# Unused TensorE products in more places, and expert weights of two layers loaded one module earlier

**Trace summary.** How to read it: one execution, slowest core, us unless ns; L and a number is a source line. 1 busy time by engine, 2 the same in 40 slices (tenths; PEclk the granted TensorE clock), 3 DMA queues, 4 the chain that set the end, 5 groups by cost and what they waited for, 6 DMA issues and landing times. The chain is left out here.

```text
span 2344.4 us, 74565 instructions
## 1 busy us (share of the span) xinstructions
PE 2208.2 (94%) x29893; PEld 1906.2 (81%) x29893; DVE 1632.0 (70%) x3699; ACT 1477.5 (63%) x3173; POOL 413.8 (18%) x356
## 2 busy tenths in 40 slices
PE   7999999988999999999787999999987999999978
PEld 6888888877788888878676888888876888888868
DVE  6788777535777777777564778777736777778632
ACT  3666667634788787878533576776743776676611
POOL 3221212002121212120002222122102222222000
PEclk8999999998999999999898899999999999999979
DMA  7667777375444443532125776777615777777345
GB/s 146 117 126 131 131 131 116 51 233 149 104 122 112 111 121 103 134 97 69 48 100 152 130 126 121 125 128 128 97 52 125 135 131 130 131 118 129 53 138 178
DMA packets 152483, 280.01 MB, mean 119 GB/s; under 512 B 32829, under 2 KB 72078, under 8 KB 152218
## 3 DMA queue, kind: packets, MB, share of 16 engines
q1 hardware_dynamic: 148842, 272.18, 56.2%
q10 hardware_dynamic: 3376, 4.03, 0.6%
HBM read 120.94 MB, written 0.33 MB: 52 GB/s over the span
## 5 line engine op out<-in xcount | busy, mean ns | idle before, releaser
L559 DVE CUSTOM_DVE_ANT_0 L1x_p_s<-L1x_p_s,L1x_mask,L1x_neg_max 128x512 f32<-128x512 f32 (+1 forms) x400 | 288.6, 742 | 57.2 <-PE L1x_p_s L320 55.1
L1232 DVE TENSOR_REDUCE L0x_tops<-L0x_m_bank 128x1 f32<-128x448 f32 x448 | 262.5, 618 | 84.4 <-PE L0x_m_bank L968 82.2
L1232 DVE TENSOR_REDUCE L2x_tops<-L2x_m_bank 128x1 f32<-128x448 f32 x448 | 262.4, 618 | 83.3 <-PE L2x_m_bank L968 80.9
L1232 DVE TENSOR_REDUCE L3x_tops<-L3x_m_bank 128x1 f32<-128x448 f32 x448 | 262.6, 619 | 82.9 <-PE L3x_m_bank L968 80.8
L452 ACT ACTIVATE L1x_prob<-L1x_p_s,L1x_neg_max 128x512 f32<-128x512 f32 (+1 forms) x400 | 274.5, 686 | 68.7 <-DVE L1x_neg_max L559 66.2
L1130 ACT ACTIVATE L2x_prob<-L2x_s_bank 128x512 f32<-128x512 f32 x448 | 220.4, 548 | 91.4 <-PE L2x_s_bank L981 85.5
L1130 ACT ACTIVATE L0x_prob<-L0x_s_bank 128x512 f32<-128x512 f32 x448 | 220.4, 548 | 90.3 <-PE L0x_s_bank L981 84.4
L1130 ACT ACTIVATE L3x_prob<-L3x_s_bank 128x512 f32<-128x512 f32 x448 | 220.4, 549 | 87.3 <-PE L3x_s_bank L981 81.4
L329 PE MATMUL L1x_p_t<-net_ident,L1x_prob 128*128 128x128 f32 x1568 | 240.4, 274 | 13.6 <-ACT L1x_probT L174 11.4
L329 PEld LDWEIGHTS L1x_p_t<-net_ident,L1x_prob 128*128 128x128 f32 x1568 | 192.7, 141 | 57.0 <-ACT L1x_probT L174 23.5
L320 PE MATMUL L1x_p_s<-L1x_k_stack,L1x_q_stack 96*128 96x512 f32 (+1 forms) x400 | 182.2, 457 | 1.9 <-DVE L1x_q_stack L542 1.9
(11 more groups left out here) (811 smaller groups left out, 5497.6 us busy)
## 6 DMA issues: line engine op xcount, KB each, us to landing
L0x_k_stack<-L0x_kT SPq DMA_DIRECT2D x333, 112.0 KB, 4.0
L2x_k_stack<-L2x_kT SPq DMA_DIRECT2D x333, 112.0 KB, 4.1
L3x_k_stack<-L3x_kT SPq DMA_DIRECT2D x333, 112.0 KB, 4.0
L1x_k_stack<-L1x_kT SPq DMA_DIRECT2D x288, 128.0 KB, 2.4
L3f_w<-in_L_ffn_w SPq DMA_DIRECT2D x16, 1024.0 KB, 7.6
L0f_w<-in_L_ffn_w SPq DMA_DIRECT2D x48, 256.0 KB, 5.9
L1x_ctx<-in_ctxT SPq DMA_DIRECT2D x24, 512.0 KB, 4.1
L0x_ctx<-in_ctxT SPq DMA_DIRECT2D x13, 896.0 KB, 5.8
```

The lines of the kernel that those rows point to most:

```text
L559: e.tensor_tensor_reduce(s, s, mask[:, odd, 0:nk], -1.0, neg_max[:, 1 - odd, h:h + 1], ALU.add, ALU.min, neg_max[:, odd, h:h + 1]).then_in ...
L1232: e.tensor_reduce(tops[:, b % 2, h, half:half + 1], m_bank[n % RING][:, 0:HALF], AX, ALU.max).then_inc(sem("m_free"), 1)
```

**Starting point.**

| | before |
|---|---|
| time, median of 3 runs (lowest to highest) | 2343.04 us (2330.57 to 2351.71) |
| the profiled execution: its time / its span | 2346.17 / 2344.4 us |
| mean granted TensorE clock | 0.969 |
| busy: PE / DVE / ACT / POOL | 94% / 70% / 63% / 18% |
| 0 to 90 us (start of layer 0): PE busy, clock | 76.15 us, 0.92 |
| 480 to 600 us (L0 attention and experts, start of L1) | 108.11 us, 0.91 |
| 700 to 1140 us (L1 cross attention) | 421.31 us, 0.99 |
| 1140 to 1320 us (L1 attention and experts, start of L2) | 153.30 us, 0.87 |
| 1300 to 1310 us (in the first block of L2 cross attention) | 9.95 us, 0.50 |
| 1740 to 1820 us (L2 attention and FFN, start of L3) | 60.99 us, 0.89 |
| 1820 to 2230 us (L3 cross attention) | 405.74 us, 1.00 |
| 2230 to 2344 us (L3 attention and experts) | 93.10 us, 0.88 |

**Task.**

```python
x = x + xattn(layernorm(x), ctx)     # 16 heads, 12544 keys; layers 0, 1, 3 with masks
x = x + attn(layernorm(x))           # L0, L2: one head; L1: delta rule with convolutions; L3: window of 32
x = x + ffn(layernorm(x))            # L0: 16 experts; L1: top 2 of 8 experts; L2: rounded FFN; L3: nearest of 8 experts
...
# L1 ffn: every expert is computed, the weights of the top two are kept
h = gelu(ln(einsum('td,edh->teh', x, w1) + b1))      # w1 [8, 256, 512]
y = einsum('teh,ehd->ted', h, w2) + b2               # w2 [8, 512, 256]
# L3 ffn: every expert is computed, the one with the largest affinity is kept
h = relu(einsum('etd,efd->etf', xn, w1) + b1)        # w1 [8, 1024, 256]
y = x + einsum('etf,edf->etd', h, w2) + b2           # w2 [8, 256, 1024]
```

**Modification.**

`keep_busy` gets larger counts at the start of every module (4 to 10 in the small ones, 4 to 16 and 4 to 18 in cross attention, 14 to 30 in window attention), and new calls stand at waits inside modules and at the ends of some. In the cross attention of layers 0, 2 and 3 six pairs of unused products are added at step `g == 5` of the first block. The expert weights of layers 1 and 3 get tiles that are allocated before the attention module in front, and their loads are issued on that module's SyncE queue behind its own weights: all eight experts in layer 1, four of eight in layer 3, where the ring of four is replaced by tiles for all eight and the last four are loaded at the module's start without waits.

```diff
--- before.py
+++ after.py
@@ -277,7 +277,7 @@
 
         @block.tensor
         def _(e):
-            keep_busy(e, p_oT, ident, 4)
+            keep_busy(e, p_oT, ident, 16)
             e.wait_ge(sem("normed"), 1)
             for c in range(DC):
                 i = e.transpose(p_t[0][:, c * P:(c + 1) * P], xn[:, c * P:(c + 1) * P], ident[:])
@@ -407,12 +407,15 @@
             over_blocks(e, body)
             for step in range(HX, HX + DRAIN):
                 behind(LAST, LAST % 2, step)
+                keep_busy(e, p_s[0], ident, 4)
 
             if has_wo:
+                keep_busy(e, p_s[0], ident, 8)
                 e.wait_ge(sem("o_final"), 1)
                 for c in range(DC):
                     i = e.transpose(p_t[0][:, c * P:(c + 1) * P], o[:, c * P:(c + 1) * P], ident[:])
                 i.then_inc(sem("o2_turned"), 1)
+                keep_busy(e, p_s[0], ident, 4)
                 e.wait_ge(sem("o2T_copied"), 1)
                 e.wait_ge(sem("out_weights"), 48)
                 for c in range(DC):
@@ -950,11 +953,11 @@
                         if k == len(y) - 1:
                             mm.then_inc(sem("pair_y_made" if turn else "half_y_made"), 1)
 
-            def unused_pairs(n):
+            def unused_pairs(n, banks=p_proj):
                 for _ in range(n):
                     for r in range(2):
-                        e.matmul(p_proj[r][:, 0:HALF], wk_part[half_rows(r), HIGH, 0, 0:P],
-                                 ctx_part[half_rows(r), 0, HIGH, 0, 0:HALF], start=True, stop=True)
+                        rows = wk_part[half_rows(r)].rearrange("p a c n -> p (a c n)")
+                        e.matmul(banks[r][:, 0:HALF], rows[:, 0:P], rows[:, 0:HALF], start=True, stop=True)
 
             def maxima(g, r):
                 b, j, half = g // WAVES, g // 4 % 4, g % 4 // 2
@@ -1024,7 +1027,7 @@
                     mm = e.transpose(m_bank[n % RING][:, j * P:(j + 1) * P], oT[:, j * P:(j + 1) * P], ident[:])
                 mm.then_inc(sem("m_made"), 1)
 
-            keep_busy(e, p_proj[1], ident, 4)
+            keep_busy(e, p_proj[1], ident, 18)
             e.wait_ge(sem("normed"), 1)
             for c in range(DC):
                 mm = e.transpose(s_bank[0][:, c * P:(c + 1) * P], xn[:, c * P:(c + 1) * P], ident[:])
@@ -1082,6 +1085,8 @@
                 elif wave == 1 and g // WAVES == NB and g % WAVES == O_WAVE:
                     keep_busy(e, p_proj[1], ident, 3)
                     turn_out(NB - 1)
+                if g == 5:
+                    unused_pairs(6, (s_bank[0], s_bank[2]))
                 if wave == 2 and pair:
                     project_round(*pair, 0, 0)
                 if wave == 3 and pair:
@@ -1089,8 +1094,8 @@
                 if wave == 0 and pair:
                     project_round(*pair, 1, 1)
 
+            keep_busy(e, p_proj[1], ident, 12)
             if has_wo:
-                keep_busy(e, p_proj[1], ident, 12)
                 e.wait_ge(sem("o_final"), 1)
                 for c in range(DC):
                     mm = e.transpose(s_bank[0][:, c * P:(c + 1) * P], o[:, c * P:(c + 1) * P], ident[:])
@@ -1419,7 +1424,7 @@
 
         @block.tensor
         def _(e):
-            keep_busy(e, p_o, ident, 4)
+            keep_busy(e, p_o, ident, 10)
             e.wait_ge(sem("ln_normed"), 1)
             turn_chunks(e, ident, p_x, xn).then_inc(sem("xn_turned"), 1)
             keep_busy(e, p_o, ident, 6)
@@ -1538,7 +1543,7 @@
 
         @block.tensor
         def _(e):
-            keep_busy(e, p_y[1], ident, 4)
+            keep_busy(e, p_y[1], ident, 10)
             e.wait_ge(sem("ln_normed"), 1)
             turn_chunks(e, ident, p_w, xn).then_inc(sem("xn_turned"), 1)
             keep_busy(e, p_y[1], ident, 3)
@@ -1640,17 +1645,33 @@
 
 
 
-def top_two_experts(nc, st, name, w):
-    m = Module(nc, name)
+class TopTwoWeights(Module):
+
+    E, H = 8, 512
+
+    def __init__(self, nc, name, w):
+        super().__init__(nc, name)
+        self.w = w
+        self.w1 = self.sb("w1", [P, self.E, DC, self.H])
+        self.w2 = self.sb("w2", [P, self.E, self.H // P, D])
+
+    def load_early(self, e):
+        for x_ in range(self.E):
+            e.dma_start(self.w1[:, x_], chunked(self.w["w1"][x_])).then_inc(self.sem(f"w1_loaded_{x_}"), 16)
+        for x_ in range(self.E):
+            e.dma_start(self.w2[:, x_], chunked(self.w["w2"][x_])).then_inc(self.sem(f"w2_loaded_{x_}"), 16)
+
+
+def top_two_experts(nc, st, m):
+    w = m.w
     sb, ps, sem = m.sb, m.ps, m.sem
     x, ident = st["x"], st["ident"]
-    E, H = 8, 512
+    E, H = m.E, m.H
     HC = H // P
     scratch, scratch2 = norm_scratch(m, "ln"), norm_scratch(m, "out")
     xn, xnT = sb("xn", [P, D]), sb("xnT", [P, DC, P])
     gate = sb("gate", [P, DC, E])
-    w1 = sb("w1", [P, E, DC, H])
-    w2 = sb("w2", [P, E, HC, D])
+    w1, w2 = m.w1, m.w2
     b1 = sb("b1", [P, E, H])
     g1, b1n = sb("g1", [P, E, HC]), sb("b1n", [P, E, HC])
     b2 = sb("b2", [E, D])
@@ -1671,10 +1692,6 @@
         @block.sync
         def _(e):
             e.dma_start(gate[:], chunked(w["gate"])).then_inc(sem("gate_loaded"), 16)
-            for x_ in range(E):
-                e.dma_start(w1[:, x_], chunked(w["w1"][x_])).then_inc(sem(f"w1_loaded_{x_}"), 16)
-            for x_ in range(E):
-                e.dma_start(w2[:, x_], chunked(w["w2"][x_])).then_inc(sem(f"w2_loaded_{x_}"), 16)
 
         @block.gpsimd
         def _(e):
@@ -1704,8 +1721,10 @@
             e.wait_ge(sem("small_weights"), 80)
             e.wait_ge(sem("weighted"), 1)
             e.transpose(p_x[0:E, 0:P], weight[:], ident[:]).then_inc(sem("weight_turned"), 1)
+            keep_busy(e, p_y[1], ident, 12)
             e.wait_ge(sem("weightT_copied"), 1)
             e.matmul(p_g[:, 0:D], weightT[:], b2[:], start=True, stop=True).then_inc(sem("b2_made"), 1)
+            keep_busy(e, p_y[1], ident, 7)
 
             def second(x_):
                 e.wait_ge(sem("activated"), x_ + 1)
@@ -1719,9 +1738,12 @@
                 if x_ >= 2:
                     e.wait_ge(sem("activated"), x_ - 1)
                 turn_chunks(e, ident, p_t[x_ % 2], h[:, x_], HC).then_inc(sem("h_turned"), 1)
+                if x_ == 1:
+                    keep_busy(e, p_y[1], ident, 9)
                 if x_ >= 1:
                     second(x_ - 1)
             second(E - 1)
+            keep_busy(e, p_x, ident, 20)
 
         @block.scalar
         def _(e):
@@ -1818,7 +1840,7 @@
 DIAG_AT = (0, 8, 16, 28, 40, 52, 62)
 
 
-def delta_rule_attention(nc, st, name, w):
+def delta_rule_attention(nc, st, name, w, load_next):
     m = Module(nc, name)
     sb, ps, sem = m.sb, m.ps, m.sem
     x, ident = st["x"], st["ident"]
@@ -1894,6 +1916,7 @@
                 e.dma_start(t, src).then_inc(sem("loop_weights"), 16)
             for t, src in last_loads:
                 e.dma_start(t, src).then_inc(sem("weights"), 16)
+            load_next(e)
 
         @block.gpsimd
         def _(e):
@@ -1912,7 +1935,7 @@
                                  start=j == 0, stop=j == TAPS[2] - 1)
                 return t
 
-            keep_busy(e, bank[7], ident, 4)
+            keep_busy(e, bank[7], ident, 10)
             e.wait_ge(sem("ln_normed"), 1)
             turn_chunks(e, ident, bank[0], xn).then_inc(sem("xn_turned"), 1)
             e.wait_ge(sem("xnT_copied"), 1)
@@ -2366,11 +2389,11 @@
                     for k in range(DC):
                         i = e.matmul(p_h[pair][:, n * P:(n + 1) * P], w1[:, k, f], xnT[:, k, :], start=k == 0, stop=k == DC - 1)
                 i.then_inc(sem("h_made"), 1)
-            keep_busy(e, p_x, ident, 12)
+            keep_busy(e, p_x, ident, 24)
             e.wait_ge(sem("w2_loaded"), 32)
             for half in range(2):
                 if half:
-                    keep_busy(e, p_x, ident, 8)
+                    keep_busy(e, p_x, ident, 20)
                 e.wait_ge(sem("h_done"), half + 1)
                 for fc in range(half * 4, half * 4 + 4):
                     e.matmul(p_o[:, 0:D], hT[:, fc, :], w2[:, fc, :], start=fc == 0, stop=False)
@@ -2441,7 +2464,7 @@
 
 
 
-def window_attention(nc, st, name, w):
+def window_attention(nc, st, name, w, load_next):
     m = Module(nc, name)
     sb, ps, sem = m.sb, m.ps, m.sem
     x, ident = st["x"], st["ident"]
@@ -2470,10 +2493,11 @@
         def _(e):
             for t, src in loads:
                 e.dma_start(t[:], src).then_inc(sem("weights"), 16)
+            load_next(e)
 
         @block.tensor
         def _(e):
-            keep_busy(e, p_o, ident, 14)
+            keep_busy(e, p_o, ident, 30)
             e.wait_ge(sem("affine"), 1)
             turn_chunks(e, ident, p_x, xa).then_inc(sem("xa_turned"), 1)
             e.wait_ge(sem("xaT_copied"), 1)
@@ -2488,7 +2512,7 @@
                 i = e.matmul(p_s[h % 2][:, (h // 2) * P:(h // 2 + 1) * P], qkT[r, h // 2, :], qkT[r, 2 + h // 2, :],
                              start=True, stop=True)
```

(78 more changed lines are left out.)

**Estimate beforehand.** Short chains of VectorE, ScalarE, DMA and TensorE were taken to bound the joints in turn, clock deficits of about 64 us capping the clock's return. Gains of 32 us less costs left 21 to 24 us off: 2320 us, range 2295 to 2345.

**Outcome.** Run time stayed within half a per cent, down by 0.47%.

| | before | after |
|---|---|---|
| time, median of 20 runs each (lowest to highest) | 2343.06 us (2330.57 to 2357.46) | 2330.64 us (2320.95 to 2339.53) |
| ratio, 95% interval | | 0.9953 (0.9937 to 0.9969) |
| span of the profiled execution | 2344.4 us | 2327.3 us |
| mean granted TensorE clock | 0.969 | 0.990 |
| PE busy | 2208.2 us | 2226.4 us |

The kernel became 12 us faster (0.5%), where 23 us were forecast. The windows of the trace after, the counterparts of the earlier trace rows: the first two are the same stretch of layer 2's first block, the third is the joints from 1132 us on, the fourth layer 2's cross attention. Behind the length stand the busy us of TensorE's products, its weight loads, VectorE, ScalarE and GpSimd, then the granted clock, the DMA share and GB/s.

The account below looks back on a forecast made before the run.

Parts of the forecast that it names:

- 32 us of gains: Whole kernel: clock kept up in first blocks, experts and joints, plus DMA waits removed by early weights, sum 32 us.
- 8 to 11 us of costs: Module heads and ends: eight small heads 4 us, three cross attentions 2 us each, module ends another us.
- the clock's worth in the small modules: Joints between cross attentions: 6 us in layer 3's experts and neighbours, 4 us layer 1's other joints, 8 us layers 0 and 2.
- products at module ends cost another us: Ends of modules: the unused products added there were claimed to lose about one us.
- The first blocks, 10 us by the clock: Layer 2's first block, TensorE full at clock 0.50 for about 10 us: products in front return about 5 us, same in layer 0.
- The heads, forecast as a cost of 8 us or more: Module starts: six more products overrun by 0.7 us, eight heads cost 4 us; three cross attentions lose 2 us each.
- The weights: Experts: early weights remove DMA waits, about 2.4 us in layer 1 and 1.85 us in layer 3.
- the bound: Whole kernel: all deficits of TensorE's clock add up to about 64 us, the most the clock can return.

**Why the prediction was wrong.**

**Forecast and outcome.** The forecast was 23 us faster, 2320 us, as 32 us of gains less 8 to 11 us of costs; measured were 12 us, 2330.64 us, ratio 0.9953. The direction was right and the size half. The main cause of the measured gain lies in the small modules between the cross attentions: in the mean of two profiles of each kernel they came out 10.5 us shorter, with new products that keep TensorE's clock up (mean 0.969 before, 0.990 after) and expert weights that no longer arrive late. Each part is needed: without the new products inside and at the ends of the small modules the kernel lost 8 us, with late weights 7 us, and with the module heads (the unused products at each module's start) short again the ratio was 0.9998. That the products work through the clock, and not by moving instructions in time, is argued and not shown. The cross attentions nearly cancelled: layer 0's came out 8 us and layer 2's 3 us shorter, layer 1's 5 us and layer 3's 7 us longer.

**The steps that failed most: the clock's worth in the small modules, and "products at module ends cost another us".** For a clock that stays up the forecast set 6 us in layer 3's experts and their neighbours, 4 us in layer 1's other joints and 8 us in those of layers 0 and 2, the last two as plain estimates. The small modules of layers 0 and 2 came out 2 us shorter instead of about 6 after the cost of their heads. Layer 3's attention and experts gave 4 us instead of 7: early weights alone, with the clock still at 0.91, brought the experts to 74.0 us, and with all new products they took 74.5 and 72.7 us. Layer 1's cross attention became 5 us longer instead of 1. These three make 11 us, about the distance between forecast and outcome (the profiles give 9 us in all, the timed runs 12). The rest came out even by luck: layer 0's cross attention gave 5 us more than forecast, layer 3's 5 us less.

**The module ends.** Forty products, four at each of ten drain steps of layer 1's cross attention (the steps behind its last block), stand in its tail between real products that waited only 0.52 and 0.82 us. They stretched the tail from 5.7 to 12.2 us; the module took 599.6 and 599.4 us with them and 592.8 and 593.3 us without. The term was mis-sized by a factor of about six: the count of products (8.8 us at 0.22 us each) had not been set against the idle time in the rows. In the total the 6 us are not resolved: ratios 0.9953 and 0.9942 with them, 0.9943 and 0.9951 without.

**The first blocks, 10 us by the clock.** The forecast read the stretch at clock 0.50 in the first block of layer 2 as the cause of lost time, 5 us there and 5 in layer 0. In layer 2 the stretch differed between executions: a second profile of the kernel before had it 3.5 us long instead of 13.7 and the module at 461.4 us instead of 465.9, and the change has 459.6 and 462.5. In layer 0 the change did take 8 us off (469.1 and 467.3 to 461.5 and 459.4), but most of it by something else. A VectorE instruction of 0.17 us was held for 3.9 us beside a subtraction of GpSimd of 4.0 us in both profiles of before, and TensorE waited 2.9 and 3.0 us for it. With GpSimd's work cut in four pieces, and no new products, layer 0's first block ended 5 us earlier, at 80.0 us, while the clock stood at 0.83 in that stretch; in the two profiles of the change it ended at 78.4 and 77.0 us, which leaves at most 2 to 3 us for the clock. The clock was low before the instruction was held, so it is not a side effect of the stall either. The change moved the instructions out of each other's way there, and at other times into it: one execution of it lost 12 us in layer 3 with three held casts. The six pairs of unused products in the first blocks by themselves gave 0.9997, and taking them out of the change left the first blocks where they were.

**The heads, forecast as a cost of 8 us or more.** The overrun exists: in layer 1's experts ten products that began at half clock put the transposes 2.6 us later, where 0.7 us were forecast. But in layer 2's cross attention 14 more products fitted in front of a projection that waited for VectorE anyway, and with the heads back at their old counts the change lost nearly all (ratio 0.9998, clock 0.985). The forecast priced the products and not what they do for the work behind them. Alone the long heads gave 0.9999: they pay only together with the other parts.

**What was right.** The weights: DMA waits of 2.4 and 1.85 us, and the two expert modules came out 1.2 to 4.1 us shorter with nothing else changed. And the bound: of the clock's deficit of 64 us only a part lies on the path. From the mean clocks, at half clock the kernel spent about 2 x (1 - 0.973) x 2341 = 126 us before and 2 x (1 - 0.990) x 2329 = 47 us after (mean clocks 0.973 and 0.990 of the later runs), 79 us less, or 40 us of TensorE's work at full clock. The Trainium skill (page "TensorE: Matmul & The Clock Gate", section "Terms") puts the penalty of slow time at that time x (1 - K/N), here half of it. By that rule, as an estimate, 79 us less would have returned 40 us; the kernel became 12 us faster, so here it is an upper bound.

**What stays open.** Whether the pairs are worth up to 5 us in the total (0.9923 with, 0.9950 without, overlapping intervals), where in the kernel the 8 us of the small modules' inner products lie, and how much of what they and the heads give is clock and how much is a better phase against GpSimd's work.

**What to carry to other kernels.**

Set the length of every filler against the idle time in front of the real product behind it, at the clock it will start with; a filler in a chain of many short waits adds itself to the path at each of them. Take a second profile of the same program before giving a slow stretch a price: a stretch at half clock may stand beside a stall, and here the stall cost more. Do not add up parts that were priced one by one: here each alone gave nothing that could be resolved, and three of them taken away cost half of the gain or more. Look at the longest instance of short VectorE instructions next to long GpSimd ones; cutting the GpSimd instructions in four gave 11 us in the kernel before and in the changed one alike.

**What the runs showed of the hardware.**

- A VectorE cast or two-input subtraction of 128x4 numbers, median 0.17 us, lasted 2.5 to 4.0 us in eleven of 51 modules when it fell beside GpSimd's subtraction of 128x1792 (4.04 us). All nineteen that took more than 2 us ended 0.02 to 0.03 us behind that subtraction. A maximum with the same tile as both inputs was held as well (3.97 us). With pieces of 128x448 (1.15 us) the longest was 1.1 us.
- In pieces GpSimd's subtractions took 58.0 us a module instead of 52.5 and its casts 26.9 instead of 21.9, and the kernel gained 11 us.
- The same program's executions differ by 20 us and more (2329.69 to 2350.91 us for the kernel before in one series). With the pieces alone the spread of twelve runs was 9 us (2327.21 to 2336.35); the change without its drain products had 11 us already without pieces (2320.05 to 2331.40), and 8 us with them (2311.11 to 2319.09).
- Layer 1's experts with early weights took 52.9 us at clock 0.86 and 52.7 us at 0.96: there the clock was worth nothing that the profiles show.
- Three parts that each gave nothing that could be resolved alone (ratios 0.9997, 0.9991 and 0.9999) gave, with the small modules' products, 0.9942 to 0.9953 together.
